# S5 and MLP outputs computed in token order with gate rows, in a two-block kernel on one core

**Trace summary.** One profiled execution on the slowest core, in us unless ns is written; L12 is line 12 of the kernel. 1 busy time (PEld: TensorE's weight loads), 2 busy tenths in 40 slices (PEclk: granted clock), 3 DMA queues, 4 the chain that ended last, 5 costly groups with the idle time before them and its releaser, 6 DMA issues.

```text
span 280.2 us, 5073 instructions
## 1 busy us (share of the span) xinstructions
PE 246.9 (88%) x1854; PEld 233.4 (83%) x1854; DVE 200.8 (72%) x427; ACT 167.3 (60%) x308; POOL 103.3 (37%) x175
## 2 busy tenths in 40 slices
PE   0889989364899999999999999999999999698894
PEld 0686979354789899999999999999899999697694
DVE  0568787579488958895989598958895798647430
ACT  2039454330488775877686678667865875472481
POOL 5745850623541264126313631463056305210100
PEclk9999997975999999999999999999999999979999
DMA  5995297493130006000500150015002000010001
GB/s 141 390 429 190 41 304 251 144 262 121 40 105 3 2 1 182 4 2 16 167 3 0 40 144 5 0 37 147 3 0 55 23 0 2 1 40 0 7 31 40
DMA packets 21403, 23.64 MB, mean 84 GB/s; under 512 B 12082, under 2 KB 16691, under 8 KB 20995
## 3 DMA queue, kind: packets, MB, share of 16 engines
q1 hardware_dynamic: 20416, 22.34, 25.9%
q10 hardware_dynamic: 962, 0.98, 1.2%
HBM read 18.30 MB, written 4.72 MB: 82 GB/s over the span
## 4 chain that ended last, share of the span: by engine, by line
PE 62%; DVE 19%; DMA 7%; SPq 6%; ACT 3%; issue 3%; ACTq 0%; POOL 0%; DVEq 0%
PE ps L858 13%; PE ps L859 11%; PE ps L860 11%; PE ps L982 6%; DMA vo<-ln 5%; PE ps L995 3%; PE ps L953 3%; PE ps L1004 2%; DMA stage<-in_wselfq 2%; SPq L368 2%; DVE bu L1320 2%; DVE bu L1330 2%; SPq L381 2%; DVE soft L1277 2%; DVE z L1325 2%
## 5 line engine op out<-in xcount | busy, mean ns | idle before, releaser
L501 POOL TENSOR_TENSOR soft<-soft,srec 128x640 f32<-128x640 f32 x16 | 20.4, 1278 | 67.2 <-DVE srec L1285 67.1
L858 PE MATMUL ps<-m_h,w_h 128*128 128x256 f32 x128 | 38.6, 302 | 2.7 <-DVE m_l L1352 2.7
L858 PE MATMUL ps<-gl_h,w_h 128*128 128x256 f32 x128 | 37.4, 292 | 1.8 <-DVE soft L1277 1.1
L860 PE MATMUL ps<-m_h,w_l 128*128 128x256 f32 x128 | 36.3, 283 | 0.0
L859 PE MATMUL ps<-m_l,w_h 128*128 128x256 f32 x128 | 36.2, 283 | 0.0
L860 PE MATMUL ps<-gl_h,w_l 128*128 128x256 f32 x128 | 36.2, 283 | 0.0
L859 PE MATMUL ps<-gl_l,w_h 128*128 128x256 f32 x128 | 36.2, 282 | 0.0
L720 ACT ACTIVATE late<-ps,small 128x256 f32<-128x256 f32 x64 | 26.7, 471 | 12.9 <-PE ps L860 12.9
L858 PEld LDWEIGHTS ps<-gl_h,w_h 128*128 128x128 f32 x128 | 24.4, 191 | 4.3 <-DVE soft L1277 3.1
L858 PEld LDWEIGHTS ps<-m_h,w_h 128*128 128x128 f32 x128 | 24.6, 192 | 3.3 <-issue 3.1
L1357 DVE TENSOR_TENSOR gl_l<-late,gl_h 128x512 fp32r<-128x512 f32 x32 | 21.4, 686 | 7.0 <-ACT gl_h L723 7.0
(11 more groups left out here) (205 smaller groups left out, 703.8 us busy)
## 6 DMA issues: line engine op xcount, KB each, us to landing
adj<-in_adj SPq DMA_DIRECT2D x8, 440.0 KB, 3.4
vo<-ln SPq DMA_DIRECT2D x8, 320.0 KB
xT<-in_xT SPq DMA_DIRECT2D x8, 256.0 KB, 3.6
late<-in_wmod SPq DMA_DIRECT2D x1, 2048.0 KB, 11.1
x<-in_x SPq DMA_DIRECT2D x8, 256.0 KB, 4.0
stage<-in_w SPq DMA_DIRECT2D x2, 1024.0 KB, 6.4
out<-res SPq DMA_DIRECT2D x8, 256.0 KB, 3.7
vo_rows<-vo SPq DMA_DIRECT2D x4, 392.0 KB, 5.2
```

The lines of the kernel that those rows point to most:

```text
L501: pool.tensor_tensor(soft[:, t], soft[:, t], srec[:, t].unsqueeze(2).broadcast_to([P, D * H, M]), ALU.mult).then_inc(probs_ready, 1)
L858: pe.matmul(out, wh, xh, start=first, stop=False, skip_group_check=True)
L860: return pe.matmul(out, wl, xh, start=False, stop=last, skip_group_check=True)
```

**Old kernel.**

| what | value |
|---|---|
| median of 3 runs | 281.63 us (281.59 to 282.11) |
| the profiled execution's own time | 282.09 us |
| its span | 280.2 us |
| TensorE (PE) busy | 246.9 us, 88% of the span |
| VectorE (DVE) busy | 200.8 us, 72% |
| ScalarE (ACT) busy | 167.3 us, 60% |
| GpSimd (POOL) busy | 103.3 us, 37% |
| chain that ended last | PE 62%, DVE 19%, DMA 7%, SP queue 6% |
| skip term `gdu<-uT,cur_a` on POOL, 128x512 | 1138 ns mean, x8 |
| first write of `ln` on DVE | at 54.17 us, after 3.11 us of waiting for the copies of `vo` |
| last PE work, ACT `late`, PE transposes, DVE `res` | 275.70, 275.86, 276.48, 276.95 us |

**Computes.**

```
mod = t @ Wm + bm
shift_a, scale_a, gate_a, shift_ff, scale_ff, gate_ff = jnp.split(mod, 6, axis=-1)
y_mod = _ln(y) * (1 + scale_a[:, None]) + shift_a[:, None]
a_y = _s5(y_mod, ...)        # 2 * Re(xs @ C^T) + D_diag * y_mod
y = y + gate_a[:, None] * a_y
...
y_norm = _ln(y) * (1 + scale_c[:, None]) + shift_c[:, None]
y_mod = y_norm * (1 + scale_ff[:, None]) + shift_ff[:, None]
h = jax.nn.gelu(y_mod @ W1 + b1)
ff_y = h @ W2 + b2
return y + gate_ff[:, None] * ff_y
```

**Change tried.** S5 output: the output weights are multiplied by the gate row (GpSimd, `gated_weights`), and TensorE uses the scan result as the stationary operand, so that the product comes out in token order; the skip term is computed from `ln` on GpSimd with two feature rows and added to `y`, and VectorE adds it to the product. MLP output: the stationary operand is now `gl_h`/`gl_l`, the moving one the weights; VectorE multiplies the product by a gate row, GpSimd adds the bias row to `y2`, and VectorE adds both. The eight transposes of each sample and ScalarE's `mlp_output` and `keep_y2` go. The gate rows (5 rows of 256) are made once, turned by one transpose, stored to DRAM, and loaded for each sample, broadcast to all partitions. `vo` has memory of its own, its copies and the value rows are made sample by sample, one turn ahead. W1 and W2 are split into high and low in quarters, the first MLP waits for each quarter alone. The orders of the prologue, of the turn, and of the last turns are new on each engine; the first turn and the last three are written out.

The core of the diff:

```diff
+            def gated_weights(u):
+                waited(pool, c_ready, u)
+                pool.wait_ge(grow_loaded[u % 3], 16 * (u // 3 + 1))
...
+                pool.tensor_tensor(cwg[:], cw[:], grow[:, u % 3, 0], ALU.mult).then_inc(cwg_ready, 1)
+            def keep_y2(u):
+                pool.wait_ge(y2_ready, u + 1)
+                pool.wait_ge(res_ready, GIVEN + u)
...
+                pool.tensor_tensor(y2_kept[:], y2[:], grow[:, u % 3, 2].unsqueeze(1).broadcast_to([P, NT, F]),
+                                   ALU.add).then_inc(kept_s, 1)
             def skip_term(u):
-                pool.wait_ge(u_ready, KT * u + KT)
-                pool.tensor_tensor(gdu[:], uT[:], cur_a[:, 6:6 + KT].unsqueeze(2).broadcast_to([P, KT, N]), ALU.mult)\
-                    .then_inc(gdu_ready, 1)
...
+                pool.tensor_tensor(skip[:], ln[:, 0], row(3), ALU.mult).then_inc(skip_step, 1)
+                pool.wait_ge(skip_step, 2 * u + 1)
+                pool.tensor_tensor(skip[:], skip[:], row(4), ALU.add).then_inc(skip_step, 1)
+            def skip_sum(u):
+                pool.wait_ge(skip_step, 2 * u + 2)
+                pool.wait_ge(y_ready, u + 1)
+                pool.tensor_tensor(skip[:], skip[:], y[:], ALU.add).then_inc(skip_ready, 1)
             # GpSimd's turn
             def turn(un, ua, ub, uc):
-                take_mlp_params(ub)
+                label_weights(ua)
                 take_s5_params(ub)
-                label_weights(ua)
-                take_gate(uc)
+                keep_y2(uc)
+                gated_weights(ub)
                 rstd_of(ub, 0)
                 skip_term(ub)
+                x_parts(un)
+                value_blocks(ua)
+                skip_sum(ub)
                 probabilities(ua, 0)
-                value_blocks(ua)
                 probabilities(ua, 1)
                 rstd_of(ub, 1)
...
             # TensorE
             def s5_out(u):
+                pe.wait_ge(cwg_ready, u + 1)
+                pe.wait_ge(cz_s, u + 1)
+                for t in range(NT):
+                    last = pe.matmul(bank(B6, NT, F)[:, t], cz[:, t * P:(t + 1) * P], cwg[:], start=True, stop=True)
+                last.then_inc(c_ready, 1)
...
-                for f in range(KT):
-                    last = pe.matmul(bank(B6, KT, N)[:, f], cw[:, f * P:(f + 1) * P], cz, start=True, stop=True)
-            def s5_transposes(u):
-            def mlp_transposes(u):
...
             def mlp_up(u, q):
-                if u == 0 and q == 0:
-                    pe.wait_ge(vo_copied, B // GB)
-                    pe.wait_ge(high["w1"], 1)
-                    pe.wait_ge(low["w1"], 1)
+                if u == 0:
+                    pe.wait_ge(low["w1"], q + 1)
...
             def mlp_down(u, q, ua):
-                for f in range(KT):
-                    cols = slice(f * P, (f + 1) * P)
+                for t in range(NT):
+                    rows_t = slice(t * P, (t + 1) * P)
                     for k in (2 * q, 2 * q + 1):
-                        last = three(ps[:, SCORE + f, 0:N], w2_h[:, k, cols], w2_l[:, k, cols], gl_h[:, k],
-                                     gl_l[:, k], k == 0, k == FT - 1)
+                        last = three(ps[:, SCORE + t, 0:F], gl_h[:, k, rows_t], gl_l[:, k, rows_t], w2_h[:, k],
+                                     w2_l[:, k], k == 0, k == FT - 1)
             # VectorE
             def normalize(u, n):
-                if u == 0 and n == 0:
-                    dve.wait_ge(vo_stored, 16 * B)
-            def gated(u):
             def s5_residual(u):
...
+                dve.tensor_tensor(y2[:], bank(B6, NT, F), skip[:], ALU.add).then_inc(y2_ready, 1)
+            def gate_output(u):
+                dve.wait_ge(kept_s, u + 1)
+                for t in range(NT):
+                    dve.wait_ge(ff_ready, NT * u + t + 1)
+                    dve.tensor_tensor(ffg[:, t], ps[:, SCORE + t, 0:F], grow[:, u % 3, 1], ALU.mult)\
+                        .then_inc(ffg_ready, 1)
             def result(u):
-                dve.wait_ge(fft_ready, u + 1)
                 dve.wait_ge(s_out, 16 * (GIVEN + u))
-                dve.tensor_tensor(res[:], bank(B7, NT, F), y2_kept[:], ALU.add).then_inc(res_ready, 1)
+                dve.wait_ge(ffg_ready, NT * (u + 1))
+                dve.tensor_tensor(res[:], ffg[:], y2_kept[:], ALU.add).then_inc(res_ready, 1)
             # ScalarE: mlp_output and keep_y2 go, and once
+            def gate_rows_out():
...
+                act.dma_start(dram["gates"].rearrange("b (r p) -> (b r) p", p=P), gate_rows[0:B * NJ * KT])\
+                    .then_inc(gates_stored, 16)
             # SyncE, in its order after the setup
+            load_gates(0)
+            load_gates(1)
+            load_gates(2)
             load_x(1)
             key_blocks(2)
+            copies_of_values(2)
```

More of the change, by code:

```diff
@@ L59 @@
 SIN_SCALE = 6.2831845
+NJ = 5
 C_ID = 0
@@ L155, in build @@
         gl = late[:, FT * N:2 * FT * N].rearrange("p (k n) -> p k n", n=N)
-        aT, cz, ffT, y2 = (late[:, 2 * k * N:(2 * k + 2) * N].rearrange("p (k n) -> p k n", n=N)
-                           for k in range(4))
+        skip, cz, ffg, y2 = (late[:, 2 * k * N:(2 * k + 2) * N].rearrange("p (k n) -> p k n", n=N)
+                        for k in range(4))
         cz = cz[:, 0]
@@ L274, in build @@
             "skv_ready", "skv_copied", "kh_ready", "kh_copied"))
-        vo_ready, vo_copied, vo_stored, vo_first, vo_rest = (sem(n) for n in (
-            "vo_ready", "vo_copied", "vo_stored", "vo_rows_first", "vo_rows_rest"))
+        vo_ready, vo_copied, vo_stored = (sem(n) for n in ("vo_ready", "vo_copied", "vo_stored"))
+        rows_loaded = [sem(f"value_rows_loaded_{k}") for k in range(2)]
         own_added, own_blocks = sem("own_added"), sem("own_blocks_ready")
@@ L333, in stepper, with all_turns @@
             return step
-        def all_turns(eng, turn, turn_bc, turn_c):
-            for i in range(B - 3):
+        def all_turns(turn):
+            for i in range(1, B - 3):
                 turn(i + 3, i + 2, i + 1, i)
-            turn(None, B - 1, B - 2, B - 3)
-            turn_bc(B - 1, B - 2)
-            turn_c(B - 1)
         @block.sync
@@ L387, in store @@
                     .then_inc(s_out, 16)
-            for signal, count in ((ff_copied, KT), (ff_ready, KT), (res_ready, 1), (s_out, 16)):
+            for signal, count in ((res_ready, 1), (s_out, 16)):
                 sp.sem_inc(signal, GIVEN * count)
@@ L439, in _ @@
                 store(i)
+                load_gates(i + 3)
             key_blocks(B - 1)
+            copies_of_values(B - 1)
+            value_rows(B - 1)
             load_x(B - 1)
-            for u in range(B - 4, B):
+            store(B - 4)
+            load_gates(B - 1)
+            for u in range(B - 3, B):
                 store(u)
@@ L625, in _ @@
             step_sizes()
+            key_blocks(0)
             label_weights(0)
-            key_blocks(0)
             input_scales()
+            value_blocks(0)
             label_weights(1)
-            value_blocks(0)
             probabilities(0, 0)
             probabilities(0, 1)
-            take_mlp_params(0)
[L634 to L643, removed]
+            x_parts(2)
+            take_s5_params(0)
+            value_blocks(1)
+            rstd_of(0, 0)
+            skip_term(0)
+            skip_sum(0)
+            probabilities(1, 0)
+            gated_weights(0)
+            label_weights(2)
+            probabilities(1, 1)
+            low_quarter("w2", 0)
+            rstd_of(0, 1)
+            take_mlp_params(0)
+            gated_weights(1)
+            take_s5_params(1)
+            low_quarter("w2", 1)
+            rstd_of(1, 0)
+            skip_term(1)
+            low_quarter("w2", 2)
+            keep_y2(0)
+            low_quarter("w2", 3)
+            value_blocks(2)
+            skip_sum(1)
+            x_parts(3)
+            probabilities(2, 0)
+            take_mlp_params(1)
+            rstd_of(1, 1)
+            probabilities(2, 1)
+            all_turns(turn)
+            label_weights(7)
+            take_s5_params(6)
+            value_blocks(7)
+            rstd_of(6, 0)
+            skip_term(6)
+            skip_sum(6)
+            take_mlp_params(6)
+            gated_weights(6)
+            gated_weights(7)
+            keep_y2(5)
+            take_s5_params(7)
+            probabilities(7, 0)
+            probabilities(7, 1)
+            rstd_of(6, 1)
+            take_mlp_params(7)
+            rstd_of(7, 0)
+            skip_term(7)
+            keep_y2(6)
+            skip_sum(7)
+            rstd_of(7, 1)
+            keep_y2(7)
         @block.scalar
@@ L723, in gelus @@
                 act.activation(gl_h[:, 2 * q:2 * q + 2], gl[:, 2 * q:2 * q + 2], ACT.Copy).then_inc(gl_hs, 1)
[L725 to L736, removed]
             def turn(un, ua, ub, uc):
+                gelus(uc, 0)
                 features_high(ua)
```

(273 more changed lines are left out.)

321 lines of the change are left out of this document (153 added, 168 removed).

**Outcome.** Change in run time: +2.1%.

The changed kernel takes 287.60 us (median of 4 executions, 285.95 to 289.74); the kernel before, beside it, 281.61 us (280.94 to 282.11). The ratio is 1.0207, 95% interval 1.0167 to 1.0248: slower by 2.1%, outside the forecast range and on the other side.

What follows compares the result with a forecast made beforehand. The prediction took TensorE to bound the full turns, busy 27.67 of 28.00 us. Gains of 8 us (transposes), 4 us (prologue) and 2.5 us (tail) sum to 14.5 us, so 267 us, range 260 to 275.

Steps and rivals of the forecast that it cites:

- What goes to GpSimd is hidden as long as it arrives in order: Full turns: work moved to GpSimd adds no time if it arrives in order, since TensorE bounds them.
- The list of about 15 us in a turn of 27 us: Full turns: GpSimd gets three more 128x512 operations, some 3.5 us, and a smaller one; about 15 us, not a limit.
- VectorE stays near 23 us: Full turns: VectorE trades the two gate operations for two others, so its busy time stays near 23 us.
- The transposes: Each sample: two sets of four transposes leave TensorE, 0.5 us of wall time a set, about 8 us in all.
- The prologue's 4 us: Prologue: less TensorE idling, as the first ln's wait behind value-table copies goes and more sample 2 work is beside first S5.
- The tail: Last turns: interleaving the last two MLPs and dropping the final ScalarE pass and transposes may give 2.5 us.
- The way to a slower end that the forecast named: GpSimd's longer list or SyncE's queue makes TensorE wait 2 us in each of eight samples: 285 us; slower 0.09.

**Why the prediction was wrong.**

The changed kernel takes 287.6 us against 281.6 us, where 267 us was forecast. The main cause is that GpSimd and VectorE keep each other waiting: VectorE's normalisations and label masks (tensor_scalar) and its subtractions of two tiles in memory stand still while a GpSimd instruction runs beside them. The change put GpSimd instructions beside VectorE instructions on which TensorE waits. With the same work on GpSimd and three waits that only start parts of it later, the kernel took 273.3 us, 14.3 us less.

**"What goes to GpSimd is hidden as long as it arrives in order" is the step that failed.** The list of about 15 us in a turn of 27 us was sized rightly (15.16 us busy in 28), but its price was paid on VectorE, not on GpSimd. In a full turn the second pair of normalisations took 2.45 us instead of 0.73, beside the label multiplication; one low part of the MLP 1.51 instead of 0.68, beside the value blocks; the label mask 0.95 instead of 0.20, beside the skip term. That is 3.3 us a turn. TensorE's visible waits rose from 0.9 to 6.9 us in four turns and the turn from 27.43 to 28.97 us. In the turns most of it is not the added work but an old instruction in a new place: starting the label multiplication after VectorE's next low part shortened the turn by 1.70 us and the kernel to 279.7 us, while taking the whole skip term but one column out of GpSimd shortened the turn by 0.40 us. In the kernel before, moving the label multiplication alone to the end of the turn before made the kernel 297.4 us; there GpSimd's next instruction follows it at once and holds the second normalisation too.

Outside the turns the added work counts: with the skip term cut to one column the kernel took 278.8 us, 8.8 us less than the changed one, of which only 1.6 us lie in the four turns. Whether it costs there by itself or by what it holds up was tested for the first turn alone.

**"VectorE stays near 23 us" failed by the same step.** Its instruction list is as long as forecast, but in a turn it was busy 25.4 us instead of 22.3, since an instruction that stands still counts as busy. With the normalisations and the low part free again it was 23.0 us.

**The transposes were right.** 1.0 us a sample was forecast. With the label multiplication and the value blocks out of the way the turn took 26.52 us, 0.91 us less than before, and TensorE was busy 0.8 us less in it.

**The prologue's 4 us did not come; 2.8 us were lost up to y (the attention block's output) of sample 2.** The forecast held that the first normalisation stood behind the copies of the value table. It did until 54.17 us, but the trace of the kernel before shows that this was not all (VectorE, then GpSimd):

```profile
54.17 3.01 DVE L1312 TENSOR_SCALAR ln<-y,mv,rstd 128x256 f32<-128x256 f32 x2 [3.11 <-DMA vo<-ln]
...
52.21 4.50 POOL L614 TENSOR_TENSOR w_l<-stage,w_h 128x2048 fp32r<-128x2048 f32 x1
```

The pair that takes 0.73 us elsewhere took 3.01 here, until just after GpSimd's W2 subtraction ended at 56.71. What made the change slow stood in the old trace already, as a duration four times the usual. After, the first pair takes 0.73 us, but the pieces of GpSimd's work stand beside the scan of sample 1, and y of sample 1, 3.2 us ahead of before, turns into y of sample 2, 2.8 us behind. With GpSimd's block started after that scan, beside the two waits in the turns, y of sample 2 came at 103.0 us, 1.1 us ahead of before; from y of sample 0 on this took 53.1 us, for 56.0 without that wait. Why y of sample 0 comes 3.3 us later than before (50.53 for 47.23; 49.7 to 52.3 in five profiles) is open: GpSimd stands for the value rows until 36.96 us and multiplies labels ahead of the first softmax product, but with that order put back the rows came later and y of sample 0 no earlier.

**The tail was right in direction, and larger.** 2.5 us were forecast; from y of sample 6 to the last result the time fell by 3.8 us (63.1 to 59.4), with the last samples' transposes in it. The two were not separated. With the skip term cut to one column it fell by 2.5 us more.

**The way to a slower end that the forecast named** was that GpSimd's results come late, or the gate rows hold the loads, and TensorE waits 2 us in each sample: 285 us. The size was near (1.7 us a turn). The mechanism was mostly not: the wait for GpSimd's softmax product was 0.4 of the 1.7 us, and it vanished with GpSimd's label multiplication and value blocks started later still. The gate rows were loaded in that kernel too, whose turn was shorter than before the change.

**What to carry to other kernels.**

Before work is moved from VectorE or ScalarE to GpSimd, look at what VectorE does at the same moment, and not only at GpSimd's free time: put GpSimd's instructions beside VectorE's reductions and its instructions with an operand in PSUM, which kept their 1.06 and 0.82 us here, and keep them off the chain that TensorE waits for, with a wait on a VectorE semaphore if need be (one such wait gave 7.9 us here). A hold does not show as a wait in the profile but as a long instruction: compare the mean time of each group with that of the same shape elsewhere, and look for a GpSimd instruction that ends just before the long one does.

**What was not expected of the hardware.**

In a string of GpSimd instructions the two engines took turns. In the first turn of the kernel whose label multiplication and value blocks were started later in the full turns, four of them ran from 85.98 to 91.42 us; four VectorE instructions came through one by one, each 0.9 to 1.1 us longer than usual, and three of GpSimd's took 1.39 to 1.46 us where 1.21 to 1.29 is usual. So this string cost VectorE about one hold per instruction of its own, and GpSimd much less. And small instructions pay as much: in the changed kernel a mask of 128x80, 0.20 us long, took 0.95 us, and a cast of 128x80, as long, 1.28 us.
